# Column sums over eight visits instead of four in the last part of a pairwise interaction kernel

### What is the reference?

```python
e = jnp.stack([tbl_0[ids[:, 0]], ..., tbl_39[ids[:, 39]]], axis=1)      # 1024 x 40 x 64
p, q = e[:, row], e[:, col]                                               # 780 pairs row < col
z = jnp.einsum('bpk,epk,bpe->bp', p, kernel, q)                           # kernel 64 x 780 x 64
h = jnp.concatenate([z, dense_ctx], axis=1)                               # 1024 x 796
h = jnp.maximum(h @ W_top1 + b_top1, 0.0)
h = jnp.maximum(h @ W_top2 + b_top2, 0.0)
y = h @ W_top3
```

### What does the change do?

In the last part, a batch whose first visit is of block 10 or later is costed against eight visits instead of four, and may hold up to nine instead of five. The ring `y` has fifteen places instead of thirteen. The lag of a batch behind its last visit (six visits), the products, the multiplications and the adds are untouched.

```diff
-K_RING, RAW_RING, Y_RING, PRODS, DIAG_RING = 4, 12, 13, 3, 3
+K_RING, RAW_RING, Y_RING, PRODS, DIAG_RING = 4, 12, 15, 3, 3
...
 ADDED_FROM = 10
+BATCHED_ADDED = 8
 LAG_ADDED = 6
...
                 batch = sum(units[start:end], [])
-                if len(batch) <= MOST or start == end - 1:
-                    cost = longest(batch) + CHANGE + UNEVEN * (len(batch) - BATCHED[part]) ** 2
+                late = PARTS[part][1] == HALF and STEPS[visits[batch[0]][0]][1] >= ADDED_FROM
+                even = BATCHED_ADDED if late else BATCHED[part]
+                if len(batch) <= even + MOST - 4 or start == end - 1:
+                    cost = longest(batch) + CHANGE + UNEVEN * (len(batch) - even) ** 2
```

### What did one profiled run look like?

One profiled execution on the slowest core, in us unless ns is written; L12 is line 12 of the kernel. 1 busy time (PEld: TensorE's weight loads), 2 busy tenths in 40 slices (PEclk: granted clock), 3 DMA queues, 4 the chain that ended last, 5 costly groups with the idle time before them and its releaser, 6 DMA issues.

```text
span 637.5 us, 11868 instructions
## 1 busy us (share of the span) xinstructions
PE 614.6 (96%) x4856; PEld 322.2 (51%) x4856; DVE 457.9 (72%) x413; ACT 70.6 (11%) x156; POOL 458.6 (72%) x386
## 2 busy tenths in 40 slices
PE   4899999999999999999999998999999999999997
PEld 2566676677567677677533333333333333333443
DVE  3477777877776787787777787889998999980000
ACT  0211100002102101101111010110100100001112
POOL 6777777777777777777777778969898999980000
PEclk9999999999999999999999999999999999999999
DMA  8334344444333443444633432313131311400000
GB/s 260 76 110 112 110 111 129 113 121 118 107 113 96 123 132 109 112 125 111 158 83 101 109 102 62 96 45 94 41 96 42 95 63 42 152 1 8 1 0 1
DMA packets 33076, 58.66 MB, mean 92 GB/s; under 512 B 9784, under 2 KB 9920, under 8 KB 32896
## 3 DMA queue, kind: packets, MB, share of 16 engines
q1 hardware_dynamic: 19584, 42.94, 21.7%
q0 software_dynamic: 9984, 10.24, 7.5%
q10 hardware_dynamic: 3456, 4.72, 2.8%
HBM read 52.89 MB, written 0.00 MB: 83 GB/s over the span
## 4 chain that ended last, share of the span: by engine, by line
PE 51%; POOL 35%; issue 11%; DVE 1%; DMA 1%; POOLq 0%; ACT 0%; DVEq 0%
POOL raw L395 31%; PE prod L455 28%; PE zsum L479 12%; PE prod L499 5%; POOL y L402 4%; PE turned L433 2%; PE prod L518 2%; DVE y L657 1%; PE turned L499 1%; PE zsum L499 1%; PE prod L462 1%; PE turned L518 1%; DMA raw<-tbl,idx 0%; DMA idx<-ids 0%; POOLq L259 0%
## 5 line engine op out<-in xcount | busy, mean ns | idle before, releaser
L657 DVE TENSOR_TENSOR y<-prod,emb 128x1024 f32<-128x1024 f32 (+1 forms) x390 | 440.7, 1190 | 101.7 <-PE prod L455 101.4
L395 POOL DMA_INDIRECT raw<-tbl,idx x312 | 295.1, 946 | 97.9 <-issue 94.5
L455 PE MATMUL prod<-emb,kw 64*128 64x256 f32 (+1 forms) x2280 | 359.1, 458 | 0.5 <-DVE y L657 0.3
L455 PEld LDWEIGHTS prod<-emb,kw 64*128 64x128 f32 x2280 | 210.2, 186 | 132.5 <-issue 75.1
L402 POOL TENSOR_TENSOR y<-y 128x1024 f32<-128x1024 f32 x70 | 163.3, 2364 | 14.4 <-DVE y L657 14.3
L479 PE MATMUL zsum<-y,cst 128*32 128x256 f32 (+1 forms) x2060 | 166.0, 435 | 5.2 <-POOL y L402 2.7
L479 PEld LDWEIGHTS zsum<-y,cst 128*32 128x32 f32 x2060 | 61.3, 109 | 96.7 <-DVE y L657 45.4
L582 ACT COPY diag<-turned 64x256 f32<-64x256 f32 (+1 forms) x59 | 25.9, 439 | 320.4 <-PE turned L433 298.6
L499 PE MATMUL prod<-z,raw 128*128 128x512 f32 x72 | 31.4, 595 | 0.0
L599 ACT COPY z<-zsum 128x256 f32<-128x256 f32 (+1 forms) x21 | 9.3, 444 | 196.0 <-PE zsum L479 189.3
L433 PEld LDWEIGHTS turned<-cst,raw 128*128 128x128 f32 x156 | 16.3, 141 | 27.8 <-issue 24.2
(11 more groups left out here) (27 smaller groups left out, 45.0 us busy)
## 6 DMA issues: line engine op xcount, KB each, us to landing
kw<-kstream SPq DMA_DIRECT2D x117, 320.0 KB
raw<-tbl,idx POOLq DMA_INDIRECT x312, 2.7
emb<-emb ACTq DMA_DIRECT2D x72, 64.0 KB, 2.4
raw<-w SPq DMA_DIRECT2D x1, 1600.0 KB, 7.0
y<-hot_tables SPq DMA_DIRECT2D x2, 512.0 KB, 7.5
hot_idx<-hot_ids SPq DMA_DIRECT2D x1, 512.0 KB, 6.1
w_sb<-w SPq DMA_DIRECT2D x1, 512.0 KB
z_rest<-z SPq DMA_DIRECT2D x32, 8.0 KB
```

Of the source, the lines that this page charges most:

```text
L395: pool.indirect_dma_start(raw[:, slot, i, EMBED * f:EMBED * (f + 1)], None, tables[field], bass.IndirectOffsetOnAxis(ap=idx[:, t, field:fi ...
L455: last = pe.matmul(acc[:, f, to], w[rows, :], emb_of[rows, kept(h, n), cols], start=True, stop=True, tile_position=(EMBED * f, 0))
L657: dve.tensor_tensor(y[:, v % Y_RING, :, used].rearrange("p f (k c) -> p f k c", k=two), prod[v % PRODS][:, :, used].rearrange("p f (k c) - ...
```

### What were the times without the change?

| | |
|---|---|
| time, median of 3 runs (lowest to highest) | 639.46 us (639.41 to 640.63) |
| profiled execution, time and span | 639.3 us, 637.5 us |
| PE (TensorE) busy | 614.6 us, 96% |
| DVE (VectorE) busy | 457.9 us, 72% |
| POOL (GpSimd) busy | 458.6 us, 72% |
| products, L455 PE | 359.1 us, 2280 instructions |
| sums, L479 PE | 166.0 us, 2060 instructions |
| multiplications, L657 DVE | 440.7 us, 390 instructions |
| adds, L402 POOL | 163.3 us, 70 instructions |
| granted TensorE clock | full in the whole span |

### What did the forecast say?

TensorE and VectorE were taken as tied at 4.63 us per four visits from block 10 on; 17 pairs at +0.7 us gave +12 us, less lone-visit batches and adds +11 us: 650.5 us, 8 in 10 for 644 to 655 us.

### What happened to the run time?

Change in run time: +1.7%.

The changed kernel takes 650.74 us (median of 4 runs, 650.15 to 651.65) against 640.05 us (639.41 to 640.78) for the kernel before on the same chip: a ratio of 1.0169, 95% interval 1.0152 to 1.0185, or 10.7 us more. The forecast was 650.5 us.

The account below looks back on a forecast made before the run.

Parts of the forecast that it names:

- The mechanism that it named: From block 10 on: three product buffers stop TensorE running further ahead, so from the fifth product it goes at VectorE's 1.16 us.
- The ends: End of the last part: GpSimd's adds, no longer pressed, give back a few tenths of a us.
- What the merging saves: On TensorE, per removed sum: 0.15 us (1.85 against 2 x 1.00 us), perhaps 0.2 us of a switch to products.
- +0.7 us: Eight visits from block 10 on: before 2 x 4.63 = 9.26 us, after 4.65 + 3 x 1.16 + 1.85 = 9.98 us.
- TensorE and VectorE are tied: Last part from block 10 on: four products and a sum take 4.63 us on TensorE, four multiplications 4.63 us on VectorE.
- The idle time behind a sum: VectorE stood idle 0.75 us behind the 1.85 us sum at 456.10; behind 1.00 us sums not, save with a transpose between.
- The strongest way to the other side: VectorE's 1.16 us is only TensorE's pace; each removed sum gives 0.15 + 0.2 us back, 17 times: 633.5 us; faster 0.07.
- 17 x 0.7 = 12 us: From block 10 on: some 36 sums become 18 or so, so 17 pairs at +0.7 us each add 12 us.
- The fifteen places for y: The two more places only keep VectorE from waiting while eight stand together; no such wait was seen before.

### Why was the prediction right?

**The forecast held in its sum, and came as close as it did by luck.** It said 650.5 us, 11 us more than before; the chip took 650.74 us against 640.05 us, a ratio of 1.0169 (1.0152 to 1.0185). The mechanism that it named is the one that the runs show; two of its terms were off, in opposite directions (see "The ends" below).

**The main cause: three product buffers let TensorE run too little ahead to bridge a sum of 1.85 us, so VectorE runs dry behind each, and then paces the products.** A sum of eight visits leaves VectorE without a product for 0.75 us; after it, TensorE makes products at 0.86 us each until the three buffers are full, and from about the fifth on waits for VectorE's 1.13 us. The period of eight visits rose from 9.26 to 9.90 us. What shows that this is the cause: with VectorE's and GpSimd's work halved (256 of 512 columns in the last part from block 10 on), the same change made the kernel 6.1 us faster (637.46 us with sums of four, 631.40 us with sums of eight). With GpSimd's work alone halved most of the loss stayed (648.56 us), with VectorE's alone halved it was gone (636.37 us; the kernel before took 640.92 us beside these two). Batches of mostly six and four visits, with the same 0.75 us idle behind a sum of 1.85 us, took 648.62 us: half as many batches were merged, but as many sums, 18, were longer than 1.0 us. That it is three buffers which set how far TensorE runs ahead is read from the kernel, where a product waits for the multiplication three visits back, and from the weight loads, which that multiplication releases; no run has another number of buffers.

**What the merging saves is real.** The prediction put it at 0.15 us for a sum and "perhaps" 0.2 us for the switch back to products. It measured 0.33 us a merge in all (9.26 against 8.93 us for eight visits with VectorE's and GpSimd's work halved): 0.14 us in the sums (2 x 1.00 against 1.85 us) and 0.19 us in the products (2 x 3.63 against 7.07 us). The 0.97 us by which eight products in a row are slower behind a busy VectorE outweigh this (about 8.04 us in place of 7.07 us): 0.97 - 0.33 = +0.64 us, where +0.7 us was forecast.

The tiling page of the Trainium skill (TensorEngine Tiling (Array Packing), Key Properties) says that going from one tiling mode to another drains TensorE. The runs are in line with it: the products are in 64-row tiles and the sums in 32-column tiles, and 0.33 us go with each pair of changes left out. They do not separate a drain from other costs of starting a row of sums or of products anew.

**"TensorE and VectorE are tied" was the step that was wrong.** The prediction took four multiplications in 4.63 us, back to back in the records, for VectorE at its limit of 1.16 us each. In runs of eight between gaps it takes 1.13 us each ((9.14 - 1.22) / 7). Before the change TensorE alone set the pace: with VectorE's and GpSimd's work halved, four products and a sum still took 4.63 us. Only a fifth product in a row was held up a little by VectorE: five in a row took 4.65 us before and 4.49 us with the halved work. VectorE had about 0.1 us of slack for every four (4.63 - 4 x 1.13), which does not show as a gap in the records, since each lasts 1.22 us and overlaps the next. The error cost the forecast little (0.7 instead of 0.64 us for eight visits), as 1.13 us is still far over TensorE's 0.86 us.

**The idle time behind a sum** was read from one place of the kernel before. The same stretch has two more sums of 1.85 us, with 1.45 us (a transpose follows) and 0.87 us idle behind them. That sums of 1.00 us leave none, save with a transpose, was not quite so: beside blocks with a diagonal product 0.18, 0.28 and 0.37 us stood behind three of them. The forecast does not rest on these.

**The strongest way to the other side** was that VectorE is only paced by TensorE and could go faster, and then 633.5 us. Half of it is so: VectorE was paced by TensorE and can go at 1.13 instead of 1.16 us, but it would have to keep up with 0.86 us. The size was right (6.1 us measured in the pair with halved work, 6 us forecast).

**The ends.** The prediction gave back a few tenths at the end, as GpSimd is less pressed. It went the other way: the sum ahead of the first dense layer waits 0.9 us longer for the last add (1.49 instead of 0.59 us). The merges cost less than forecast: the profiles have 9.95 us up to that sum and 0.85 us in it (it holds eight visits now, 1.92 instead of 1.07 us), 10.8 us in all, and 9.9 us without the longer wait, or 0.55 us for each of 18 merges, where the forecast had 17 x 0.7 = 12 us, less a microsecond for batches that had a long sum already and for the adds. The two misses, merges forecast too dear and an end forecast too cheap, nearly cancel.

**The fifteen places for y** were forecast only to keep VectorE from waiting for a place while eight visits stand together. With them and batches of four the kernel took 639.81 us against 639.84 us.

### What carries over to other kernels?

Between a producer that alternates two kinds of work and its consumer, count how long the buffers last. In one batch of the changed kernel VectorE had work for 3.34 us from the moment TensorE began the last product before the sum (469.98 to 473.32 us). In the same time TensorE had to do that product, the sum and one more product, which took 4.09 us (to 474.07 us): 1.13, 1.85 and 1.10 us. The difference is the idle 0.75 us. With a sum of 1.00 us the same count gives 3.2 us, an estimate, which fits in. So a batch may be lengthened only up to there. Grouping the sums saves 0.33 us a merge here, but the time fell only when VectorE was made faster; more buffers might do it too, which no run shows. And look for a spot of the kernel before where the longer sum already occurs: a sum of 1.85 us with 0.75 us of idle time behind it gave the price of the others.

### What was not expected of the hardware?

- A run of records without a gap is no proof that the engine is at its limit. VectorE's four multiplications in 4.63 us showed no idle time, and it can do them at 1.13 us each, 4.52 us.
- The multiplication, with one input in PSUM and one in SBUF, kept its 1.13 us whether GpSimd's adds in SBUF took 2.36 us or 1.27 us and left gaps. The SBUF page of the Trainium skill (SBUF — State Buffer, SBUF: two separate sides) says that VectorE and GpSimd contend for a shared pair of ports only when VectorE's operation has two SBUF inputs or is in a two-port mode; the runs agree, as far as this operation goes: it has one SBUF input.
- With VectorE's multiplications halved, GpSimd is the next limit, 0.3 us behind: 9.27 us of adds for eight visits against 8.93 us on TensorE. The profiled span was 633.7 us with whole adds and 629.6 us with halved ones; 1.5 us of these 4.1 us lie ahead of the stretch's first sum.
